# Feed-forward biases as matmuls, gelu over 512 columns, work moved between engines, and new orders, in a two-layer conditioned transformer

### What does this kernel compute?

```python
# layer 0
tp = swiglu(cond @ w_t1 + b_t1) @ w_t2 + b_t2          # shift and scale, twice
h = rmsnorm(x, g1) * (1 + scale1) + shift1
x = x + mha(rope(h @ w_qkv + b_qkv)) @ w_ao + b_ao
h = rmsnorm(x, g2) * (1 + scale2) + shift2
a, gate = split(h @ w_fc + b_fc)                        # 256 -> 2 x 1024
x = x + (a * gate * sigmoid(gate)) @ w_fo + b_fo        # 1024 -> 256
# layer 1
mod = silu(cond) @ ada_w.T + ada_b                      # shift, scale, gate, twice
h = layernorm(x) * (1 + scale) + shift
x = x + gate_msa * (masked_mha(h) @ proj_w.T + proj_b)
h = layernorm(x) * (1 + scale2) + shift2
x = x + gate_mlp * (gelu_tanh(h @ fc1_w.T + fc1_b) @ fc2_w.T + fc2_b)
```

### What was edited?

- The biases of both feed-forward layers are turned once into a float16 tile (high parts in partitions 0 to 31, low parts in 32 to 63), and each group of feed-forward matmuls now begins with one more matmul, of that tile with a broadcast unit column. There are 48 such groups a core: 16 for each layer-0 job, 8 for each layer-1 job.
- So the biased copy of the gate by ScalarE goes, VectorE reads the gate and the other half from PSUM, and gelu no longer needs a bias for each 128 rows: it runs over 512 columns, 16 instructions instead of 32.
- ScalarE instead of VectorE makes the wide (float32) input of three jobs: a10, a11, f10 (two instructions each).
- Low parts: those of w_fc of layer 0 (four) go from VectorE to GpSimd, those of layer 1 (qkv, fc, fo: six) from GpSimd to VectorE.
- Layer-1 norm statistics are taken for each tile of 128 tokens as it is done ("moments"), instead of both together.
- All four orders are new. The warm matmuls go from 48 to 53, of which two now stand in a01.score (warm.1) and one in b11.st (warm.3).

```diff
+                elif kind == "wide":
+                    act.wait_ge(sem(f"{stream}_turned"), KT * job + KT - n)
+                    act.wait_ge(sem(f"mods{layer}_made"), 2 if (stream, layer) == ("a", 0) else 4)
+                    m = mods[:, s, layer, 0 if stream == "a" else 4:]
+                    act.activation(h32[stream][:, n], turned[stream][n][:, 0:TOK], ACT.Identity,
+                                   bias=m[:, 2 + n:3 + n], scale=m[:, n:n + 1]).then_inc(sem(f"{stream}_wide"), 1)
...
                 elif kind == "tanh" and layer == 0:
-                    act.wait_ge(sem(f"{stream}_fc"), fc_base(job) + n + 1)
-                    if n == 0 and s == 0:
-                        act.wait_ge(sem("half_gate_b"), 1)
-                    act.activation(work[stream][:, n % 2, 0:TOK], fc_bank[stream][n % 2][:, TOK:2 * TOK], ACT.Tanh, scale=0.5,
-                                   bias=half_gate_b[:, n:n + 1]).then_inc(sem(f"{stream}_tanh"), 1)
-                    act.activation(xs[stream][:, n % 2, 0:TOK], fc_bank[stream][n % 2][:, TOK:2 * TOK], ACT.Identity,
-                                   bias=b_col[:, FC0_B + HT + n:FC0_B + HT + n + 1]).then_inc(sem(f"{stream}_gate"), 1)
+                    act.wait_ge(sem("f_fc"), fc_base(job) + n + 1)
+                    act.activation(work["f"][:, n % 2, 0:TOK], pF[n % 2][:, TOK:2 * TOK], ACT.Tanh, scale=0.5).then_inc(
+                        sem("f_tanh"), 1)
                 elif kind == "gelu":
                     act.wait_ge(sem(f"{stream}_fc"), fc_base(job) + n + 1)
                     if n >= 2:
                         act.wait_ge(sem(f"{stream}_glo"), n - 1)
-                    for j in range(2):
-                        src = fc_bank[stream][n % 2][:, j * TOK:(j + 1) * TOK]
-                        m = 2 * n + j
-                        act.activation(wide[stream][:, n % 2, j * TOK:(j + 1) * TOK], src, ACT.Gelu_apprx_tanh,
-                                       bias=b_col[:, FC1_B + m:FC1_B + m + 1])
-                        act.activation(parts16[stream][0][:, m], src, ACT.Gelu_apprx_tanh,
-                                       bias=b_col[:, FC1_B + m:FC1_B + m + 1]).then_inc(sem(f"{stream}_gelu"), 1)
+                    src = fc_bank[stream][n % 2][:, :]
+                    hi = parts16[stream][0][:, 2 * n:2 * n + 2].rearrange("p a t -> p (a t)")
+                    act.activation(wide[stream][:, n % 2], src, ACT.Gelu_apprx_tanh).then_inc(sem(f"{stream}_gelu"), 1)
+                    act.activation(hi, src, ACT.Gelu_apprx_tanh).then_inc(sem(f"{stream}_gelu"), 1)
 
...
+                elif kind == "fcb":
+                    if n == 0:
+                        dve.wait_ge(sem("cols_in"), 16)
+                        dve.wait_ge(sem("vectors_cleared"), 3)
+                        for c in 0, QUAD:
+                            dve.tensor_copy(fc_cols[:, c:c + sum(NFC)], b_col[:, FC0_B:FC0_B + sum(NFC)]).then_inc(
+                                sem("fc_cols"), 1)
+                    else:
+                        dve.wait_ge(sem("fc_turned"), 1)
+                        own.link(dve.tensor_copy(fc_bias[:], pT[:, 0:P]))
+                        low = slice(QUAD, 2 * QUAD)
+                        dve.tensor_tensor(fc_bias[low], pT[low, 0:P], fc_bias[low], ALU.subtract).then_inc(sem("fc_bias"), 1)
...
+            def moments(st, s, t):
+                if st == "a":
+                    dve.wait_ge(sem("f_done"), TT * s + t + 1)
+                else:
+                    dve.wait_ge(sem("b_done"), TT * (SEQS + s) + t + 1)
+                own.link(dve.bn_stats(bn6[st][:, t], source[st, 1][s][:, t]))
+                dve.memset(settled[:], 0.0)
+                own.add(dve.bn_aggr(mv[st][:, t], bn6[st][:, t]))
...
                 if kind == "silu":
-                    dve.wait_ge(sem(f"{stream}_tanh"), done)
-                    dve.wait_ge(sem(f"{stream}_gate"), done)
-                    dve.scalar_tensor_tensor(out=work[stream][:, n % 2, 0:TOK], in0=work[stream][:, n % 2, 0:TOK], scalar=1.0,
-                                             in1=xs[stream][:, n % 2, 0:TOK], op0=ALU.add, op1=ALU.mult).then_inc(
-                                                 sem(f"{stream}_silu"), 1)
+                    dve.wait_ge(sem("f_tanh"), done)
+                    dve.scalar_tensor_tensor(out=work["f"][:, n % 2, 0:TOK], in0=work["f"][:, n % 2, 0:TOK], scalar=1.0,
+                                             in1=pF[n % 2][:, TOK:2 * TOK], op0=ALU.add, op1=ALU.mult).then_inc(
+                                                 sem("f_silu"), 1)
                 elif layer == 0:
-                    dve.wait_ge(sem(f"{stream}_silu"), done)
-                    dve.scalar_tensor_tensor(out=hid[stream][:, n], in0=fc_bank[stream][n % 2][:, 0:TOK], scalar=b_col[:, FC0_B + n:FC0_B + n + 1],
-                                             in1=work[stream][:, n % 2, 0:TOK], op0=ALU.add, op1=ALU.mult).then_inc(
-                                                 sem(f"{stream}_hid"), 1)
+                    dve.wait_ge(sem("f_silu"), done)
+                    dve.tensor_tensor(hid["f"][:, n], pF[n % 2][:, 0:TOK], work["f"][:, n % 2, 0:TOK], ALU.mult).then_inc(
+                        sem("f_hid"), 1)
...
+                elif kind == "fcb":
+                    pe.wait_ge(sem("ids_made"), 2)
+                    pe.wait_ge(sem("fc_cols"), 2)
+                    pe.transpose(pT[:, 0:P], fc_cols[:], id32[:]).then_inc(sem("fc_turned"), 1)
...
                     for j, m in enumerate((n, HT + n) if layer == 0 else (2 * n, 2 * n + 1)):
                         dst, rows = fc_bank[stream][n % 2][:, j * TOK:(j + 1) * TOK], slice(m * P, (m + 1) * P)
+                        unit = sel[:, NFC[0] * layer + m:NFC[0] * layer + m + 1].to_broadcast([P, TOK])
+                        pe.matmul(dst, fc_bias[:], unit, start=True, stop=False)
                         for k in range(KT):
                             for e in range(2):
-                                pe.matmul(dst, w[:, e, k, rows], x16[:, 0, k], start=(k + e == 0), stop=False)
+                                pe.matmul(dst, w[:, e, k, rows], x16[:, 0, k], start=False, stop=False)
                         for k in range(KT):
                             if n + j == 0:
```

The orders, for the stretches that are spoken of (VectorE from the first row maxima to the second job, TensorE from the last values on, GpSimd whole):

```diff
VectorE
- a00.slots.3 w00.fc.0 c00.mods1.0 a01.h.0 w00.fc.1 a01.h.1 a01.lo.0 a01.lo.1 w00.fc.2 a01.cos.0 a01.qkr.0 a01.cos.1 a01.qkr.1 c00.gates.0 a01.rows.0 a01.rows.1 w00.fc.3 a01.keep.1 b00.on.0
+ a00.slots.3 a01.norm.1 c00.mods1.0 a01.h.0 a01.h.1 a01.lo.0 a01.lo.1 c00.gates.0 a01.cos.0 a01.qkr.0 a01.cos.1 a01.qkr.1 a01.rows.0 a01.rows.1 w10.qkv.0 b00.on.0 b00.on.1 a01.keep.1
TensorE
- b11.values.3 f10.turn_x.0 b11.heads.0 b11.on_turn.0 b11.on_turn.1 b11.proj.0 b11.proj.1 f10.fc.0 f10.fc.1 g11.turn_x.0 f10.fc.2 g11.fc.0 g11.fc.1 f10.fc.3 g11.fc.2 g11.fo.0 g11.fc.3 g11.fo.1 f10.fo.0 f10.fo.1 f10.fo.2 f10.fo.3 g11.fo.2 g11.fo.3
+ f10.turn_x.0 b11.st.14 b11.st.15 b11.values.2 b11.values.3 b11.heads.0 f10.fc.0 b11.on_turn.0 b11.on_turn.1 b11.proj.0 b11.proj.1 f10.fc.1 f10.fc.2 g11.turn_x.0 f10.fc.3 g11.fc.0 g11.fc.1 g11.fc.2 g11.fo.0 g11.fo.1 f10.fo.0 f10.fo.1 f10.fo.2 g11.fc.3 f10.fo.3 g11.fo.2 g11.fo.3
GpSimd
- c00.bias.0 a00.pow.0 w00.qkv.0 w00.qkv.1 a01.pow.0 b00.xb.0 f00.pow.0 w10.fo.0 f00.xb.0 w10.qkv.0 w10.fc.0 b01.xb.0 w10.qkv.1 a10.pow.0 f01.pow.0 w10.fc.1 b10.xb.0 f01.xb.0 a11.pow.0 f10.pow.0 w10.fo.1 f10.xb.0 b11.xb.0 g11.xb.0 g11.pow.0
+ c00.bias.0 a00.pow.0 w00.qkv.0 w00.qkv.1 a01.pow.0 w00.fc.0 b00.xb.0 w00.fc.1 w00.fc.2 w00.fc.3 b01.xb.0 f00.xb.0 f00.pow.0 b10.xb.0 a10.pow.0 f01.xb.0 f01.pow.0 a11.pow.0 f10.xb.0 b11.xb.0 f10.pow.0 g11.xb.0 g11.pow.0
```

More of the change, by code:

```diff
@@ new lines @@
+        b01.values.0 b01.st.4 b01.st.5 a01.score.10 a01.score.11 a01.score.12 f00.fc.0 f00.fc.1 b01.st.6
+        a01.score.13 a01.score.14 b01.st.7 f00.fc.2 f00.fc.3 a01.turn.6 f00.fc.4 b01.st.8 b01.st.9
+        b01.values.1 f00.fc.5 f00.fc.6 a01.score.15 b01.st.10 b01.st.11 f00.fc.7 f00.fo.0 a01.turn.7
+        f00.fo.1 b01.st.12 b01.st.13 f00.fo.2 f00.fo.3 b01.st.14 b01.st.15 b01.values.2 b01.values.3
+        b01.heads.0 a10.turn_x.0 b01.on_turn.0 b01.on_turn.1 b01.proj.0 b01.proj.1 a10.qkv.0 a10.qkv.1
@@ new lines @@
+        b10.st.7 a10.turn.7 b10.values.0 b10.st.8 b10.st.9 b10.st.10 a11.turn_x.0 b10.st.11 b10.values.1
+        b10.st.12 a11.qkv.0 a11.qkv.1 a11.qkv.2 a11.qkv.3 a11.turn.0 b10.st.13 b10.st.14 a11.turn.1
+        a11.turn.2 a11.turn.3 b10.values.2 a11.score.0 a11.score.1 a11.score.2 b10.st.15 a11.score.3
+        b10.values.3 a11.score.4 a11.score.5 b10.heads.0 a11.score.6 a11.turn.4 a11.score.7 b10.on_turn.0
+        b10.on_turn.1 b10.proj.0 b10.proj.1 a11.turn.5 a11.score.8 b11.st.0 a11.score.9 b11.st.1
@@ L103 @@
+        f10.fo.2 g11.fc.3 f10.fo.3 g11.fo.2 g11.fo.3
     """,
     "DVE": """
[L105 to L113, removed]
@@ L119 @@
[L119 to L128, removed]
@@ new lines @@
```

(49 more changed lines are left out.)

115 lines of the change are left out of this document (38 added, 77 removed).

### Where does the old version spend its time?

One profiled execution on the slowest core, in us unless ns is written; L12 is line 12 of the kernel. 1 busy time (PEld: TensorE's weight loads), 2 busy tenths in 40 slices (PEclk: granted clock), 3 DMA queues, 4 the chain that ended last, 5 costly groups with the idle time before them and its releaser, 6 DMA issues.

```text
span 207.9 us, 3960 instructions; the slowest of 8 cores (200.3 to 207.9 us)
## 1 busy us (share of the span) xinstructions
PE 184.3 (89%) x1494; PEld 113.3 (54%) x1494; DVE 145.4 (70%) x369; ACT 118.5 (57%) x236; POOL 40.5 (19%) x59
## 2 busy tenths in 40 slices
PE   6796988899999899999899989998997797869993
PEld 1343453433465357667457856763564334658882
DVE  4428799967999938740669799966369988865353
ACT  2233272866984728955366846537762787459900
POOL 8363300000000100399110000631000019030000
PEclk9999999856999859999999999999999999999999
DMA  5998971500039510000000000000000000000002
GB/s 116 294 289 299 352 257 27 126 29 2 3 102 271 181 56 2 3 0 0 0 3 0 2 3 0 2 5 0 0 3 0 0 3 0 0 0 3 0 30 76
DMA packets 8659, 13.19 MB, mean 63 GB/s; under 512 B 2356, under 2 KB 5944, under 8 KB 8640
## 3 DMA queue, kind: packets, MB, share of 16 engines
q1 hardware_dynamic: 8216, 12.90, 20.1%
q10 hardware_dynamic: 424, 0.04, 0.2%
HBM read 12.40 MB, written 0.53 MB: 62 GB/s over the span
## 4 chain that ended last, share of the span: by engine, by line
PE 61%; DVE 20%; ACT 9%; issue 5%; DMA 3%; POOL 1%; POOLq 0%; DVEq 0%; ACTq 0%
PE pV L992 8%; PE pF L1035 7%; PE pF L1048 6%; DVE neg_max L800 5%; PE pX L980 5%; ACT probs L544 3%; PE pF L1039 3%; PE pS L952 3%; PE pS L965 3%; DMA cond<-in_cond 3%; PE pT L952 2%; PE pX L1004 2%; PE pS L927 2%; PE pV L853 2%; PE pX L905 1%
## 5 line engine op out<-in xcount | busy, mean ns | idle before, releaser
L544 ACT ACTIVATE probs<-pX 128x512 f32<-128x512 f32 x64 | 36.2, 598 | 13.2 <-PE pX L980 10.0
L800 DVE TENSOR_REDUCE neg_max<-pS 128x2 f32<-128x512 f32 x44 | 29.3, 684 | 4.6 <-PE pS L965 3.1
L1035 PE MATMUL pF<-h_f,w_fc 128*128 128x256 f16 x160 | 25.2, 282 | 0.9 <-DVE hidden L828 0.8
L980 PE MATMUL pX<-qT,kT 64*128 64x256 f16 x128 | 21.0, 286 | 3.1 <-ACT probs L544 1.5
L992 PE MATMUL pV<-probs,v_ones 128*32 128x256 f32 x256 | 19.1, 431 | 0.4 <-ACT probs L544 0.4
L1035 PEld LDWEIGHTS pF<-h_f,w_fc 128*128 128x128 f16 x160 | 15.1, 101 | 6.2 <-DVE hidden L828 2.2
L437 POOL TENSOR_TENSOR rs_f<-rs_f,minus_half 128x2 f32<-128x2 f32 x3 | 2.1, 692 | 79.7 <-DVE rs_f L660 50.8
L965 PE MATMUL pS<-kT,qT 64*128 64x256 f16 x88 | 15.0, 284 | 2.3 <-DVE neg_max L800 1.3
L853 PE MATMUL pV<-idle 128*128 128x512 f16 x48 | 15.9, 461 | 1.1 <-DVE idle L580 1.1
L1048 PE MATMUL pF<-w_fo,hidden 128*128 128x256 f32 x64 | 15.5, 388 | 0.4 <-DVE hidden L828 0.4
L1039 PE MATMUL pF<-h_f,w_fc 128*128 128x256 f16 x80 | 15.8, 280 | 0.0
(11 more groups left out here) (186 smaller groups left out, 398.0 us busy)
## 6 DMA issues: line engine op xcount, KB each, us to landing
stage_fc<-in_fc SPq DMA_DIRECT2D x6, 512.0 KB, 12.9
stage_qkv<-in_qkv SPq DMA_DIRECT2D x4, 384.0 KB, 6.5
hidden<-in_ada SPq DMA_DIRECT2D x1, 1536.0 KB, 13.8
w_fo<-in_fo SPq DMA_DIRECT2D x1, 1024.0 KB, 15.8
stage_fc<-in_fo SPq DMA_DIRECT2D x2, 512.0 KB, 7.7
gate<-gates_dram SPq DMA_DIRECT2D x2, 512.0 KB, 4.5
probs<-in_t SPq DMA_DIRECT2D x1, 512.0 KB, 5.1
rope_c<-in_t SPq DMA_DIRECT2D x2, 256.0 KB, 7.1
```

Of the source, the lines that this page charges most:

```text
L544: act.activation(probs[:, n % PRING].rearrange("p k t -> p (k t)"), pX[n % 2][:, :], ACT.Exp, scale=SCALE).then_inc(sem("b_exp"), 1)
L800: dve.tensor_reduce(neg_max[:, t, 2 * p + e:2 * p + e + 3:2], tiles(use_bank(("score", n))[:, :]), AX.X, ALU.max, negate=True).then_inc(se ...
L980: ins = pe.matmul(pX[n % 2][:, k * TOK:(k + 1) * TOK], kT[s][rows, n // 2, k * P:(k + 1) * P], qT[s][rows, n // 2], start=True, stop=True)
L1035: pe.matmul(dst, w[:, e, k, rows], x16[:, 0, k], start=(k + e == 0), stop=False)
```

### What were the times without the change?

| what | before |
|---|---|
| time, median of 3 runs | 210.29 us (209.91 to 211.05) |
| the profiled execution's own time | 209.95 us |
| its span on the slowest core (core 3) | 207.9 us |
| spans and mean granted TensorE clock, cores 0 to 3 | 200.3 (0.998), 202.7 (0.983), 206.8 (0.959), 207.9 (0.957) |
| the same, cores 4 to 7 | 206.7 (0.959), 201.2 (0.999), 205.3 (0.958), 203.2 (0.983) |
| busy share of the span, core 3: TensorE, VectorE, ScalarE, GpSimd | 89%, 70%, 57%, 19% |
| share of the chain that ended last: TensorE, VectorE, ScalarE | 61%, 20%, 9% |

### What did the forecast say?

The prediction took TensorE, busy 89% of the slowest core's span, to bound the kernel. Its terms: 210.3 + 4.2 - 2 - 1.5 - 0.5 - 2.2 = 208.3 us, 8 times in 10 between 203.5 and 212.3.

### What happened to the run time?

The kernel now needs 3.9% less time.

The changed kernel takes 201.91 us (median of 4 executions, 201.13 to 202.69) beside 210.10 us (209.13 to 211.05): a ratio of 0.961, interval 0.9543 to 0.9678. It is 8.2 us faster.

What follows compares the result with a forecast made beforehand.

Steps and rivals of the forecast that it cites:

- makes the range wide: Which cores fall to the low clock, and for how long, moves the slowest core by several us; no term in the sum.
- Bias matmuls, 4.2 us on the path: 48 added TensorE matmuls of 256 columns: some 5.2 us in all, 1.7 in the last stage, 4.2 counted as added time.
- Low parts off VectorE in its full stretch, 2 us: From 42 to 52 us, four low parts (4.9 us together) leave VectorE: perhaps 2 us saved, less on a low-clock core.
- Gate copies and gelu, 1.5 and 0.5 us: Feed-forward on ScalarE: sixteen gate copies gone saves 1.5 us; wider gelu frees near 8 us behind full TensorE, saving 0.5.
- Orders, moments and wide inputs, 2.2 us: Per-tile statistics, wide inputs on ScalarE and feed-forward work drawn into gaps of the last attention: 2.2 us saved.
- The strongest way to the other side: TensorE limits nearly throughout, all 5.2 us of matmuls on the path, low clock lasting as now, only 3 back: 212.5 us.

### Why was the prediction right or wrong?

Forecast: 208.3 us, 203.5 to 212.3, as faster. Measured: 201.9 us. The direction was right, the size four times too small (2.0 us against 8.2), and the time lies below the range.

**Main cause.** The new orders, together with the work that they place (the swap of the low parts, the wide inputs on ScalarE, the late warm matmuls), carry the gain. With the new operations (bias matmuls, gelu over 512 columns, no gate copy) in the old orders the kernel took 210.55 us, no faster than the 209.73 us of before beside it. With the new orders and what they place it took 201.9. They act in two ways. TensorE's clock: a core spent 11.2 us at the lower level of its clock before and 2.1 us after, and of the 7.8 us by which the slowest core's span fell (207.6 to 199.8), 4.3 are this by a straight line through the cores' spans and clocks. The path: the span that the same line gives for a core at full clock went from 200.7 to 197.2 us. The new orders with the old operations were not run, and the wide inputs and the statistics per tile were not tried alone.

**The step that failed** is the one by which the low clock, that is which cores fall to it and for how long, only "makes the range wide". I took it as chance that falls the same on both kernels, and gave it no term in the sum. It was the largest term, 4.3 us. The kernel before showed its size: cores with mean clocks from 0.957 to 0.999 had spans from 207.9 to 200.3, so up to 7.6 us of the slowest core's span hung on it; the losses of clock near 40, 66 and 160 us followed stretches in which TensorE was busy 1.0 to 1.7 of 2 us; and the change put warm matmuls into the last two. It did not show which cores would fall, as others with the same stretch kept their clock. Taking the three late warm matmuls out of the changed kernel brought 2.4 us back (204.3 us), by the clock. What they do is shown from 60 to 80 us, in one profiled execution of each kernel: with them no core fell there, in the new orders or in the old ones, without them four or five of eight did. The third, near 160 us, shows no effect of its own. A part of the 2.4 us is chance, as half of the clock that was lost more lay near 40 us, ahead of the matmuls that were taken out. The rest of the clock's gain, from 11.2 to 4.8 us at the lower level, was there without them. The operations alone left it at 9.7, so it belongs to the orders with what they place; which of their moves does it is not shown.

**Bias matmuls, 4.2 us on the path.** Oversized: leaving them out of the changed kernel saved 2.9 us of full-clock span, of 5.2 us that I counted for them. In the last stage, where I saw no gap and counted 1.7 us, leaving them out saved 0.6 us (23.4 to 22.8). In the old orders they show more there: with all the new operations the last stage took 24.9 us instead of 24.0.

**Low parts off VectorE in its full stretch, 2 us.** Wrong as a term by itself. The whole stretch from the first row maximum to the first residual got 0.9 us shorter. With the swap alone the old kernel took 222.1 us (at a low clock in all executions, so its size is uncertain), and 216.6 us with the new GpSimd order; with the low parts put back alone the changed kernel took 214.6 us. I priced what left VectorE (4 x 1.22 us) and not what GpSimd does to it while it works: a copy of 128 x 4 beside GpSimd's low parts took 0.65 us instead of 0.17. In these runs the swap went with a gain only in the new orders; that this is because they give GpSimd's work moments when VectorE can bear it is likely but not shown, as the low parts that were put back also stood in places of my choice.

**Gate copies and gelu, 1.5 and 0.5 us.** Together smaller, as far as it can be told: the operations alone cost 2.8 us of full-clock span, their bias matmuls 2.9 (measured in the other orders), which leaves about 0.1 us of gain, within the error of both. That ScalarE would be relieved behind a full TensorE, for nothing, was right: its busy time from 180 to 190 us on core 0 fell from 9.63 to 3.69 us (in part because the stage begins some 3 us earlier), TensorE stayed full, and the last stage as a whole got only 0.6 us shorter.

**Orders, moments and wide inputs, 2.2 us.** Undersized: from the operations in old orders to the changed kernel the full-clock span fell 6.3 us, swap included, where I had 4.2 us for these and the swap together. In the timeline one piece is plain. VectorE's small steps for the norm of the last feed-forward but one (the inverse root of the variance) on core 0 before ran beside GpSimd's low parts and additions:

```profile
163.74 2.56 POOL L428 TENSOR_TENSOR w_fo<-stage_fc,w_fo 128x256 f16<-128x256 f32 x4
163.81 0.60 ACT L548 ACTIVATE oT<-pV 128x512 f32<-128x512 f32 x1
...
164.46 0.59 DVE L681 SCALAR_TENSOR_TENSOR rs_f<-rs_f 128x2 f32<-128x2 f32 x1
...
165.09 0.59 DVE L683 SCALAR_TENSOR_TENSOR rs_f<-rs_f 128x2 f32<-128x2 f32 x1
...
165.72 2.02 DVE L692 TENSOR_SCALAR xn_f<-x,mv_f,rs_f 128x256 f32<-128x256 f32 x2
```

On core 1 after, where GpSimd's additions come ahead of the exponentiation and w_fo's low part is VectorE's:

```profile
158.82 0.70 POOL L440 TENSOR_TENSOR rs_f<-rs_f,minus_half 128x2 f32<-128x2 f32 x1 [4.35 <-DVE rs_f L676]
...
159.56 0.16 DVE L691 TENSOR_TENSOR rs_f<-rs_f 128x2 f32<-128x2 f32 x1 [0.81 <-POOL rs_f L440]
...
159.75 0.16 DVE L692 SCALAR_TENSOR_TENSOR rs_f<-rs_f 128x2 f32<-128x2 f32 x1
159.95 0.16 DVE L694 SCALAR_TENSOR_TENSOR rs_f<-rs_f 128x2 f32<-128x2 f32 x1
160.15 0.74 DVE L703 TENSOR_SCALAR xn_f<-x,mv_f,rs_f 128x256 f32<-128x256 f32 x2
```

The three steps went from 0.6 us each to 0.16, and the two norms from 2.02 us to 0.74: 2.4 us of VectorE. How much of it reached the end is not shown; the stage to the end of the last attention shortened by only 0.1 us.

**The strongest way to the other side** (all added matmuls on the path, clock as before, 212.5 us) did not come true, as neither of its reasons held: 2.3 of 5.2 us of the matmuls fell into gaps, and the clock did not stay as before.

### What carries over to other kernels?

Where the cores of one execution differ by their granted clock, the gap between the slowest core and the one at full clock is a term of the sum: look for the thin stretch of TensorE ahead of each fall, and ask whether the change fills or widens it. Two idle matmuls in one such gap kept every core's clock behind it, in the old orders and in the new ones; with a third elsewhere, of which no effect was seen, they were worth at most 2.4 us in the new orders and 1.3 us in the old ones. Moving work from VectorE to GpSimd must be priced together with what GpSimd runs beside: put its long instructions where VectorE reads PSUM or waits, and not right behind an exponentiation on GpSimd, where VectorE's small steps use its result. Here orders and placement were one change: each half alone (the swap in the old orders 216.6 us even with the new GpSimd order, the new orders and operations without the swap 214.6) was slower than the kernel before.

### What did the runs show of the hardware?

A GpSimd instruction that reads SBUF held up some VectorE instructions for most of its own length. The copy of layer-1 modulation values, the same two instructions before (core 0, GpSimd idle) and after (core 1, beside GpSimd's low parts), by busy us and mean ns:

```profile
L646 DVE COPY mods<-ada 128x4 f32<-128x4 f32 x2 | 0.3, 167 | 0.0
```

```profile
L659 DVE COPY mods<-ada 128x4 f32<-128x4 f32 x2 | 1.3, 648 | 0.0
```

That is 167 against 648 ns, with GpSimd's pieces 668 ns long; beside additions of 1.25 us each, with the swap alone, a VectorE step of 128 x 8 took 1.21 us instead of 0.20 and one of 128 x 2 took 1.11 us instead of 0.16. Row maxima, which read PSUM, stayed at 682 to 685 ns in both kernels. The Trainium skill, "SBUF — State Buffer", section "Who interferes with whom", says that the two engines share one pair of ports under an exclusive lock, which VectorE needs for an instruction with two SBUF inputs or in a two-port mode, and that the second to issue is blocked until the first is done. The trace agrees: the steps that grew have two SBUF inputs or are a copy or a norm's scaling, and the time that they grew by, 0.5 or 1.0 us, is less than one GpSimd instruction (0.67 or 1.25 us). GpSimd's pieces grew in places too: of its twelve low parts on core 1 the median took 0.67 us and the longest 1.19 us; what held that one up is not shown.

The clock fell between its two levels, 2.4 and 1.2 GHz, after stretches in which TensorE was still partly busy (1.39 of 2 us on core 1 before), not only after idle ones, and stayed low for 3 to 10 us with TensorE busy for most of that time (1.3 to 2.0 of every 2 us). The longest wait of TensorE on core 1 from 60 us to its fall at 66 us was the 0.52 us that this row shows:

```profile
65.96 1.08 PE L896 MATMUL pF<-id,xn_f 128*128 128x128 f32 x4 [0.52 <-DVE xn_f L690]
```

Cores with nearly the same stretch did not all fall: core 5 before kept 1.00 where core 1, with the same busy time there, went to 0.50.
